# Plain fp32 products, two context buffers and a later shared sum between attention and the experts

## The diff under test

The first part's products (out projection, gate, shared up and down) take fp32 operands and run once each; the copies and subtractions that made the parts are gone, and the shared expert's weights are loaded as fp32 by themselves. `cn` and `rb` have two buffers; batches 0 and 1 are loaded and multiplied within attention, and the load of batch i + 3 waits for the out projection of batch i + 1. Four batches of x, the route table and one part of the padding rows are loaded within attention. VectorE adds the shared sum of batch i - 2 ahead of the choice of batch i, and at the end of the first part the count product stands ahead of the last shared down products. The tiles' operands have memory of their own. Seven experts' weights are split into parts instead of eight.

```diff
@@ load_context and context
+        sp.dma_start(cn[:, b % 2, c], rows[0]).then_inc(cn_ld[b % 2], 16)
+        sp.dma_start(rb[:, b % 2, c], bass.AP(rden_dram.tensor, b * (H * S) + c * (H // MC * S),
+                                              [[S, H // MC], [0, DH], [1, S]])).then_inc(cn_ld[b % 2], 16)
+def context(dve, g, b):
+    cn, rb = g["cn"], g["rb"]
+    dve.wait_ge(g["cn_ld"][b % 2], 16 * 2 * MC * (b // 2 + 1))
+    dve.tensor_tensor(cn[:, b % 2], cn[:, b % 2], rb[:, b % 2], ALU.mult).then_inc(g["c_ready"], 1)
@@ attend, SyncE and VectorE
                         load_context(sp, g, 0)
+                        load_context(sp, g, 1)
...
                 dve.reciprocal(den[:], den[:]).then_inc(den_inv, 1)
+                for b in range(2):
+                    context(dve, g, b)
@@ finish, SyncE
-                sp.wait_ge(s["c_lo"], 2)
-                load_context(sp, g, 1)
+                sp.wait_ge(s["wo_mm"], 2)
+                load_context(sp, g, 2)
...
-                    if i + 3 < B:
-                        sp.wait_ge(s["c_lo"], 2 * (i + 3))
+                    if i >= 1 and i + 3 < B:
+                        sp.wait_ge(s["wo_mm"], 2 * (i + 1) + 2)
                         load_context(sp, g, i + 3)
@@ finish, VectorE
                 for i in range(B):
-                    if i + 1 < B:
+                    if 1 <= i < B - 1:
                         residual(i + 1)
+                    if i >= 2:
+                        add(i - 2)
                     choose(i)
-                    running(i)
-                    if i + 3 < B:
-                        context(i + 3)
-                    if 1 <= i <= LAST:
-                        low(i - 1)
-                    slots(i)
-                    if i + 3 < B:
-                        context_lo(i + 3)
-                    if i + 1 < B:
-                        lows(i + 1)
-                    if 1 <= i <= LAST:
-                        add(i - 1)
-                    for k in (2 * i, 2 * i + 1):
-                        weights_lo(k)
+                    if i < B - 1:
+                        running(i)
+                        slots(i)
+                    else:
+                        slots(i)
+                        running(i)
+                    if i + 3 < B:
+                        context(dve, g, i + 3)
+                    if i < NR:
+                        for k in (2 * i, 2 * i + 1):
+                            weights_lo(k)
                 tile_table()
-                low(LAST)
-                add(LAST)
+                add(B - 2)
+                add(B - 1)
@@ finish, TensorE: out projection, gate, shared up
-                            for k, (c, (a, z)) in enumerate((c, hl) for c in range(MC) for hl in HL):
-                                ins = pe.matmul(pX[:, 1, t2, D * u:D * u + D], cT[:, a, c, t:S:TT],
-                                                wo_p[:, z, c], start=k == 0, stop=k == 5)
+                            for c in range(MC):
+                                ins = pe.matmul(pX[:, 1, t2, D * u:D * u + D], cn[:, b % 2, c, t:S:TT], wo_f[:, c],
+                                                start=c == 0, stop=c == MC - 1)
...
-                    for k, (c, (a, z)) in enumerate((c, hl) for c in range(MC) for hl in HL):
-                        ins = pe.matmul(pX[0:NR, 0, 0], ga_p[:, a, c], x2T[:, b % XB, c, z], start=k == 0, stop=k == 5)
+                    for c in range(MC):
+                        ins = pe.matmul(pX[0:NR, 0, 0], ga_f[:, c], x2T[:, b % XB, c], start=c == 0, stop=c == MC - 1)
...
+                    for c in range(MC):
+                        ins = pe.matmul(pU[:, m], w_sh[:, 0, c, P * m:P * m + P], x2T[:, b % XB, c],
+                                        start=c == 0, stop=c == MC - 1)
@@ finish, TensorE: shared down, and the order at the end
+                            for m in range(2):
+                                ins = pe.matmul(pD[:, t2, u], h_f[:, m, P * t:P * t + P], w_sh[:, 1, m],
+                                                start=False, stop=m == 1)
...
-                turn_shares(LAST)
-                shared_up(LAST, 0)
+                shared_up(B - 1, 0)
                 pe.wait_ge(s["tab_chain"], 3 * B)
                 pe.matmul(pX[:, 1, 0, 0:NE], ones_b[:], cum[:, B], start=True, stop=True).then_inc(s["cnt_mm"], 1)
-                shared_up(LAST, 1)
-                shared_down(LAST)
+                turn_shares(B - 2)
+                shared_down(B - 2)
+                shared_up(B - 1, 1)
+                turn_shares(B - 1)
+                shared_down(B - 1)
```

More of the change, by code:

```diff
@@ L49 @@
 XW = D + 2
-XB = 3
+XB = 2
 XR = 3
@@ L61 @@
 RW = P + NE + STEPS + NE * NE + NTP + B * 2 * TT
-LAST = B - 1
+BE = 6
+SMALL = 8
 NYL = 4
@@ L144, in layer_kernel @@
         b2_low = sb("b2_low", [3 * NE, 1], F32)
-        cn = sb("cn", [P, MC, S], F32)
-        rb = sb("rb", [P, MC, S], F32)
+        cn = sb("cn", [P, 2, MC, S], F32)
+        rb = sb("rb", [P, 2, MC, S], F32)
+        w_sh = sb("w_sh", [P, 2, MC, D], F32)
+        x1c = sb("x1c", [P, BE - 2, TT, D], F32)
+        route_sb = sb("route", [P, RW], F32)
         den_early = sb("den_early", [P, DW], F32)
         ctx_sb = sb("ctx_sb", [P, 2, S], F32)
-        cn_ld, rden_out = sem("cn_ld"), [sem("rden_out0"), sem("rden_out1")]
+        cn_ld, rden_out = [sem("cn_ld0"), sem("cn_ld1")], [sem("rden_out0"), sem("rden_out1")]
+        c_ready, route_ld, x_late, pad_out = sem("c_ready"), sem("route_ld"), sem("x_late"), [sem("pad_out0"), sem("pad_out1")]
         c_out = [sem("ctx_out0"), sem("ctx_out1")]
@@ L253, in project @@
         w_f, xt = g["wst"][:, 0:3], g["x1"]
-        hot = sb("hot", [NB, VLEN + FARS * S], F32)
+        hot = g["x1c"][0:NB].rearrange("p b t d -> p (b t d)")[:, 0:VLEN + FARS * S]
         w_p = sb("w_p", [P, 2, 3, MC, D], F32R)
@@ L260, in project @@
         rstd = sb("rstd", [P, 2, TT], F32)
-        xh = sb("xh", [P, TT, D], F32)
+        xh = g["cn"][:, 0].rearrange("p c (u d) -> p (c u) d", d=D)
         xT = sb("xT", [P, 2, 2, MC, S], F32R)
@@ L530, in load_weights @@
 def load_weights(sp, g, k):
-    w = (g["w1"], g["w2"])[k % 2][(NE - 1 + k // 2) % NE]
+    w = (g["w1"], g["w2"])[k % 2][k // 2]
     sp.dma_start(g["wst"][:, k % WS], w.rearrange("(c p) n -> p c n", p=P)).then_inc(g["wst_ld"][k % WS], 16)
@@ L615, in slot, with load_late @@
                         loads["step"](sp, quad + 1, u, quad % 2 == 1)
+                def load_late(u):
+                    for b in (2 + 2 * u, 3 + 2 * u):
+                        if b < BE:
+                            sp.dma_start(g["x1c"][:, b - 2], g["x_p"][b]).then_inc(g["x_late"], 16)
+                    if u == 3:
+                        sp.dma_start(g["route_sb"][:], g["route"]).then_inc(g["route_ld"], 16)
+                        sp.dma_start(g["xs_dram"][NR * RS:NR * RS + (NR - 1) * TS],
+                                     g["pad_rows"][NR:].rearrange("e p d -> (e p) d")).then_inc(g["pad_out"][1], 16)
                 for quad in range(QUADS - 1):
@@ L619, in _ @@
                         slot(4 * quad + u, u, quad)
+                        if quad == QUADS - 2:
+                            load_late(u)
                 sp.dma_start(g["wo_f"][:], g["woT"].rearrange("(c p) o -> p c o", p=P)).then_inc(g["small_ld"], 16)
@@ L628, in _ @@
                     sp.dma_start(g["x1"][:, par], g["x_p"][par]).then_inc(g["x_ld"][par], 16)
+                for n, w in enumerate((g["w1"], g["w2"])):
+                    sp.dma_start(g["w_sh"][:, n], w[NE - 1].rearrange("(c p) n -> p c n", p=P)).then_inc(g["small_ld"], 16)
                 for k in range(WS):
@@ L825, in finish @@
         g[n] for n in ("wst", "x1", "wo_f", "ga_f", "eb", "b1s", "b2f", "b2_low", "ctx_sb"))
-    cn, rb = g["cn"], g["rb"]
+    cn, rb, w_sh, x1c, route = g["cn"], g["rb"], g["w_sh"], g["x1c"], g["route_sb"]
     wst_ld, x_ld, small_ld = g["wst_ld"], g["x_ld"], g["small_ld"]
+    c_ready, route_ld, x_late, pad_out = g["c_ready"], g["route_ld"], g["x_late"], g["pad_out"]
     with ExitStack() as ctx:
         sb, ps, sem = mk(ctx)
[L830 to L833, removed]
+        w1p = sb("w1p", [P, NR, 2, MC, HID], F32R)
+        w2p = sb("w2p", [P, NR, 2, MC, D], F32R)
         den = sb("den_late", [P, DW], F32)
-        cT = sb("cT", [P, 2, MC, S], F32R)
-        x1c = sb("x1c", [P, B - 2, TT, D], F32)
+        x1d = sb("x1d", [P, B - BE, TT, D], F32)
+        xgT = sb("xgT", [P, 2, 2, S], F32R)
+        hT = sb("hT", [P, 2, 2, S], F32R)
+        w1c = sb("w1c", [P, 2, 2, MC * HID], F32R)
         stats = sb("stats2", [P, TT, 6], F32)
@@ L843, in finish @@
         xr_flat = sb("xr", [P, XR * TT * 2 * XW], F32)
-        x2T = sb("x2T", [P, XB, MC, 2, S], F32R)
+        x2T = sb("x2T", [P, XB, MC, S], F32)
         lgT = sb("lgT", [NE, S], F32)
@@ L886, in finish @@
         yl = [yl_rows[:, a] for a in range(NYL - 1)] + [yl_last]
[L887 to L890, removed]
```

(126 more changed lines are left out.)

40 lines of the change are left out of this document (10 added, 30 removed).

## The program it belongs to

```
x: [8, 512, 256] fp32
x = x + attention(layernorm(x))          # 16 heads of 16, relative position bias, out projection by Wo
n = layernorm(x)                         # 4096 tokens
logits = n @ gate_w.T + expert_bias      # 7 routed experts, top 2, softmax of the two
shared = gelu(n @ sw1 + sb1) @ sw2 + sb2
routed = sum over the two chosen experts of w * (gelu(n @ rw1[e] + rb1[e]) @ rw2[e] + rb2[e])
x = x + shared + routed
```

## Baseline

| what | value |
| --- | --- |
| time, median of 3 runs | 920.39 us (917.96 to 920.43) |
| profiled execution | 919.4 us, span 917.6 us |
| PE, DVE, ACT, POOL busy | 790.8, 646.1, 497.9, 259.1 us |
| chain of waits, largest share | DMA of `rb` from the inverse denominators, 5% of the span |
| scatter of rows (GpSimd, L1020) | 64 of 1,018 ns, 65.2 us |

### Profiler output for the unedited kernel

One profiled execution on the slowest core, in us unless ns is written; L12 is line 12 of the kernel. 1 busy time (PEld: TensorE's weight loads), 2 busy tenths in 40 slices (PEclk: granted clock), 3 DMA queues, 4 the chain that ended last, 5 costly groups with the idle time before them and its releaser, 6 DMA issues. The chain is left out here.

```text
span 917.6 us, 18666 instructions
## 1 busy us (share of the span) xinstructions
PE 790.8 (86%) x6353; PEld 578.0 (63%) x6353; DVE 646.1 (70%) x1959; ACT 497.9 (54%) x756; POOL 259.1 (28%) x405
## 2 busy tenths in 40 slices
PE   4889689999999999999999944889897879999920
PEld 2678546666666666666565534667775559999920
DVE  5466288888888888888888144776565437777746
ACT  2344206666666666666666722654455228777710
POOL 1112011111111111111111121554446505666630
PEclk9989858999999999999999967787777669999965
DMA  4899883534454345433335254333322153555459
GB/s 113 254 347 317 269 186 95 159 111 115 124 146 124 105 136 159 133 111 101 100 98 162 88 194 170 127 126 106 114 71 92 70 164 118 164 163 162 141 219 379
DMA packets 74489, 140.77 MB, mean 153 GB/s; under 512 B 14504, under 2 KB 34624, under 8 KB 74222
## 3 DMA queue, kind: packets, MB, share of 16 engines
q1 hardware_dynamic: 64434, 119.52, 42.2%
q0 software_dynamic: 9792, 19.54, 6.5%
q10 hardware_dynamic: 172, 0.56, 0.3%
HBM read 85.70 MB, written 56.78 MB: 155 GB/s over the span
## 5 line engine op out<-in xcount | busy, mean ns | idle before, releaser
L694 DVE CUSTOM_DVE_ANT_0 sums<-pS,near 128x512 bf16<-128x512 f32 x512 | 329.2, 687 | 53.1 <-PE pS L754 44.9
L725 ACT ACTIVATE prob<-pE 128x1024 f32<-128x1024 f32 x256 | 248.4, 1022 | 153.3 <-PE pE L779 153.3
L779 PEld LDWEIGHTS pE<-bandT,place 64*128 64x128 f32 x2048 | 166.2, 189 | 12.3
L779 PE MATMUL pE<-bandT,place 64*128 64x244 f32 (+2 forms) x2048 | 163.5, 271 | 0.0
L754 PE MATMUL pS<-k_st,q_st 48*128 48x512 f32 x512 | 140.0, 477 | 10.5 <-DVEq L680 7.6
L754 PEld LDWEIGHTS pS<-k_st,q_st 48*128 48x128 f32 x512 | 64.0, 193 | 120.1 <-DVE nmax L694 86.9
L793 PE MATMUL pC<-prob,v_aug 128*32 128x512 f32 x1024 | 135.7, 604 | 1.0 <-ACT ctx_sb L733 1.0
L771 PE MATMUL pE<-q_st,k_st 62*128 62x512 f32 x512 | 114.7, 403 | 2.0 <-DMA q_st<-negated_maxima 2.0
L1020 POOL DMA_INDIRECT routed_rows<-xr,slot_i x64 | 65.2, 1018 | 38.4 <-DVE slot_i L1163 19.6
L1540 PE MATMUL pD<-w2p,h_p 128*128 x456 | 62.5, 286 | 0.5 <-DVE h_p L1231 0.5
L771 PEld LDWEIGHTS pE<-q_st,k_st 62*128 62x128 f32 x512 | 57.4, 188 | 8.3 <-ACT prob L725 5.0
(11 more groups left out here) (172 smaller groups left out, 1147.8 us busy)
## 6 DMA issues: line engine op xcount, KB each, us to landing
xr<-routed_rows SPq DMA_DIRECT2D x38, 258.0 KB, 2.9
q_parts<-qk SPq DMA_DIRECT2D x16, 512.0 KB, 5.1
k_parts<-qk SPq DMA_DIRECT2D x16, 512.0 KB, 5.2
q_st<-q_parts SPq DMA_DIRECT2D x64, 128.0 KB, 2.8
k_st<-k_parts SPq DMA_DIRECT2D x64, 128.0 KB, 2.9
ctx<-ctx_sb SPq DMA_DIRECT2D x32, 256.0 KB, 2.7
near<-bias_by_distance SPq DMA_DIRECT2D x16, 448.0 KB, 5.0
xr<-expert_rows SPq DMA_DIRECT2D x12, 512.0 KB, 7.4
```

The source lines that it names most:

```text
L694: dve.tensor_tensor_reduce(sums[:, r % 4], pS[:, unit % PS], near[:, hg % 2, j, lead:lead + S], -1.0, BIG, ALU.add, ALU.min, nmax[:, j, t: ...
L725: act.activation(prob[:, par, 2 * step:2 * step + 2], pE[:, 2 * (step % 2):2 * (step % 2) + 2], ACT.Exp).then_inc(exp_done, 1)
L779: ins = pe.matmul(pE[:, bank + side, a:z], place[rows, half], bandT[rows, (quad // 2) % 2, pair, part, lead:lead + z - a], start=False, st ...
```

## Expected

The prediction took the loop to be bound by waits through the single context buffer and the lowered TensorE clock; savings of 17 us (start), 25 us (seven turns) and 6 us (end) sum to 48 us: 872 us, range 852 to 893 us.

## Measured

The edit saved 6.1% of the run time.

The changed kernel takes 863.33 us (859.56 to 868.85, 10 runs); the kernel before takes 920.58 us in the same runs. The ratio is 0.9387 with a 95% interval of 0.936 to 0.9413, some 57 us less. The profiled execution's span is 865.0 us against 917.6 us, so the two traces have 52.6 us of it to account for.

What follows compares the result with a forecast made beforehand.

Steps and rivals of the forecast that it cites:

- The mechanism that it named: Loop over eight batches: the single context buffer's reload, 7.32 us, delays VectorE and the ranks; TensorE idles 3.49 us, its clock drops.
- The 9.99 us ahead of the first logits turn: At the start, TensorE was said to be held 9.99 us by the same wait for the single context buffer.
- the clock would stay at its upper level without the gap: In the loop, TensorE's clock, 0.50 behind the gap, was expected to stay mostly at its upper level with two buffers.
- a plain product costs about what three did: First part's products: a plain fp32 product was estimated at 0.91 us, beside 0.84 us in three parts.
- 2.6 us of copies and subtractions per batch: In the loop, ScalarE and VectorE were each to lose about 2.6 us of copies and subtractions per batch.
- the start: From attention to the first logits turn: about 17 us saved.
- the loop: Seven turns between attention and the expert tiles at about 17.5 instead of 21 us: 25 us saved.
- the end: End of the loop: about 6 us saved because the table no longer waits for the last shared sums.
- The feared slower case: Plain products at the lower clock throughout, some 29 us a batch, giving about 950 us; slower had a chance of 0.05.
- GpSimd's scatters: In the loop, eight scatters of some 1.3 us a batch and the deviation chain keep the period above 14 us.

## Review

### Why the prediction was right

The forecast was 872 us, 48 us less; the measured time is 863.33 us, 57 us less. The mechanism that it named is the one that the runs show; the sizes of its terms were off in both directions.

**The main cause is the wait for the single context buffer, and the low TensorE clock that it brought; it is about 27 us of the 57.** It is the largest part that the runs isolate. With a second buffer alone the kernel before took 890.89 us where it took 918.05 us, and the changed kernel with one buffer again took 890.64 us where it took 863.33 us with two. Both ways of asking give about the same size, though not the same split: taking the wait out of the kernel before saved 15.0 us of TensorE's busy time in the loop, at the higher clock, and 7.8 us of its idle time, and putting it back into the changed kernel cost 14.6 us of TensorE's idle time and 6.3 us of longer products in the loop. With one buffer the reload of a batch's inverse denominators held VectorE's in-order queue, the ranks came late, and TensorE idled 2.29 to 3.49 us ahead of the row turn in three turns of the kernel before. Seven turns of the loop took 147.3 us before and 124.5 us with the second buffer. The 9.99 us ahead of the first logits turn, which the prediction put down to the same wait, became 3.30 us with the second buffer alone.

**That the clock would stay at its upper level without the gap was right in the steady turns, and the clock is most of what the second buffer saves in the loop.** The granted clock was 0.50 (1.2 of 2.4 GHz) in the 9 us behind a gap of 3.49 us, and 1.00 in the turn with a gap of 0.38 us, which took 17.05 us. With the wait left in place and useless products put into the gap, the clock stayed at 1.00 in five turns and the seven took 129.9 us: 17.4 us less than before, of the 22.8 us that the second buffer alone saves there. In the changed kernel's last turn the clock still fell, to a mean of 0.90, behind a gap of 2.15 us. The Trainium skill says the same in "TensorE: Matmul & The Clock Gate", "Loop structure matters more than you think": a loop that waits for a DMA between its products lets the clock drop. The trace agrees, with 0.50 behind the gap of 3.49 us, although here TensorE waited for VectorE and only VectorE for the DMA.

**That a plain product costs about what three did was right, so in a steady turn the products bring nothing.** The estimate was 0.91 us for a product of 512 columns, and it takes 0.99 us. Out projection fell from 5.64 to 3.88 us; up rose from 1.67 to 1.98 us, gate from 1.55 to 1.88 us and a down group from 0.97 to 1.13 us. A turn at the upper clock took 17.05 us before and takes 17.17 us now (from 603.72 to 620.89 us). "FP8 and Floating Point Precision", "TensorE Precision Notes" of the Trainium skill says that true fp32 goes through the array in four passes. The trace does not show passes; it shows up at 1.19 times the time of its three-part form.

**What the prediction sized too small is what the rest of the change saves away from the steady turns.** It spoke of 2.6 us of copies and subtractions per batch and gave them no term of their own. With the second buffer in both, and the old order at the end in both, the kernel with three-part products took 890.89 us and the one with plain products 873.05 us, some 18 us apart. By their traces 5.6 us lie between attention and the first logits turn, 9.8 us in the seven turns, of them 4.4 us in the first (14.9 to 10.5 us) and 3.3 us in the last (21.7 to 18.4 us), and 6.2 us from there to the first tile; a later end of attention takes back 2.1 us and the tiles 2.7 us. In the first turn TensorE waited 2.02 us for the subtraction of the rows' low part, and its gate then took 2.73 us at a lowered clock; with plain products it waited 0.74 us for the copy, and the gate took 1.88 us. That the plain products make the whole of the 18 us is not shown: the two kernels also differ in the moved shared sum, in the two batches multiplied within attention, in earlier loads and in one expert's weights fewer to split. The moved sum alone brought the three-part products nothing in the loop, 127.0 us against 124.5 us for the seven turns.

**By terms of the sum:** the start was forecast at 17 us and gave 13.0 us; the loop was forecast at 25 us, with 17.5 us a turn, and gave 32.3 us, since the first turn has no shared products and took 12.3 us and the steady ones 17.17 us; the end was forecast at 6 us and gave 10.5 us. The start was sized 4 us too large and the other two 12 us too small, and 3.3 us went back in attention and the tiles, so that the total comes near is in part luck. The reason given for the end, the count product ahead of the last shared sums, was right but is 4.7 us of it: with the old order at the end the kernel took 873.05 us, and the first tile came 28.8 us behind the last logits turn and not 24.0 us. With three-part products, a second buffer and the new order the kernel took 890.82 us, no less than with the second buffer alone, because the last shared products then waited 5.26 us for a subtraction that stood behind the table; whether three-part products could use the new order with the subtraction ahead of the table is open.

**The feared slower case, plain products at the lower clock throughout, did not come:** TensorE is busy 16.8 of 17.2 us in a turn, and the clock is 1.00. GpSimd's scatters did not set the turns, as expected: it is busy about 11 us of a turn.

### What to carry to other kernels

Where an in-order engine loads into a single buffer, look at the engine that waits for it one step further on: a gap of two or three microseconds in TensorE cost the kernel before more in clock than in waiting. A turn that once ran without the gap shows in the profile what the loop can reach. Cheaper preparation of operands can pay in the first turn of a pipelined loop, where no other batch's work covers it, even when a steady turn does not change; for the start, the last turn and the end this is likely but was not taken apart here. A new order at the end paid here only when the work that it moves back did not end last.

### What was not expected of the hardware

Adding nine unused products of 512 columns to each of six turns made the kernel faster, 903.27 us against 918.05 us, ratio 0.9865. The length of the gap alone did not decide whether the clock fell. These are row turns behind gaps: two in the kernel before, one with a second buffer and three-part products, one in the changed kernel, and one in the changed kernel with one context buffer. At the upper clock a row turn takes 1.06 us.

```profile
639.65 1.94 PE L1449 MATMUL pX<-ident,xr 128*128 128x128 f32 x8 [2.29 <-DVE ranks L1155]
...
664.17 1.06 PE L1449 MATMUL pX<-ident,xr 128*128 128x128 f32 x8 [2.57 <-DVE ranks L1155]
```

```profile
601.04 1.71 PE L1450 MATMUL pX<-ident,xr 128*128 128x128 f32 x8 [0.72 <-DVE ranks L1156]
```

```profile
660.29 1.79 PE L1418 MATMUL pX<-ident,xr 128*128 128x128 f32 x8 [2.15 <-ACT xr L1305]
```

```profile
686.85 1.09 PE L1417 MATMUL pX<-ident,xr 128*128 128x128 f32 x8 [2.15 <-ACT xr L1304]
```

The gap of 2.57 us left its row turn at 1.06 us but slowed the down products and the gate behind it. The two gaps of 2.15 us differ: behind the first the clock fell, behind the second it stayed at 1.00. Even a gap of 0.72 us was followed by a slow row turn once, while the next turn of that kernel, with 0.73 us, kept its speed. What decides between them no run here shows.
